# Maxima on 64 rows and a new order of a visit in the narrow cross-attention, half of the convolution on TensorE, and one stream of tiles in the sparse experts

**Profiler page.** One profiled execution on the slowest core, in us unless ns is written; L12 is line 12 of the kernel. 1 busy time (PEld: TensorE's weight loads), 2 busy tenths in 40 slices (PEclk: granted clock), 3 DMA queues, 4 the chain that ended last, 5 costly groups with the idle time before them and its releaser, 6 DMA issues. The chain is left out here.

```text
span 5217.2 us, 105214 instructions
## 1 busy us (share of the span) xinstructions
PE 4335.3 (83%) x41600; PEld 3396.4 (65%) x41676; DVE 3160.3 (61%) x5361; ACT 2315.9 (44%) x4075; POOL 1096.7 (21%) x813
## 2 busy tenths in 40 slices
PE   6999999999986337999977999998697999994167
PEld 4676767676753225888845788886485888884055
DVE  4777777777735664444343667765465667666833
ACT  2454545454523112444332666664334666662033
POOL 1334344444314420000030011100321011100022
PEclk9999999999987667999988999999798999997578
DMA  2111111111100003433100111110011111112075
GB/s 65 39 44 39 45 38 46 38 45 39 47 19 16 4 12 93 112 111 110 45 28 26 42 39 38 38 40 19 11 45 41 38 39 39 38 38 97 2 285 173
DMA packets 223148, 276.87 MB, mean 53 GB/s; under 512 B 34148, under 2 KB 192619, under 8 KB 221804
## 3 DMA queue, kind: packets, MB, share of 16 engines
q1 hardware_dynamic: 215820, 251.65, 16.3%
q0 software_dynamic: 6880, 18.85, 1.7%
HBM read 250.86 MB, written 29.88 MB: 54 GB/s over the span
## 5 line engine op out<-in xcount | busy, mean ns | idle before, releaser
L534 POOL TENSOR_TENSOR b_e_sum<-b_e_sum,b_e 128x1024 f32<-128x1024 f32 (+1 forms) x176 | 422.4, 2400 | 738.6 <-ACT b_e L740 738.6
L1247 DVE TENSOR_REDUCE b_max_parts<-b_maxima 128x4 f32<-128x1024 f32 (+1 forms) x448 | 497.7, 1111 | 112.0 <-PE b_maxima L1089 101.8
L839 DVE TENSOR_TENSOR b_eL<-b_e,b_eH 128x1024 fp32r<-128x1024 f32 (+1 forms) x208 | 446.0, 2144 | 120.5 <-ACT b_eH L743 119.1
L1216 ACT ACTIVATE b_e<-b_scores 128x1024 f32<-128x1024 f32 (+1 forms) x416 | 405.1, 1021 | 149.5 <-PE b_scores L1110 149.5
L740 ACT ACTIVATE b_e<-b_pair 128x1024 f32<-128x1024 f32 (+1 forms) x208 | 212.9, 1024 | 434.0 <-PE b_pair L603 434.0
L1259 DVE TENSOR_TENSOR b_e_of_both<-b_e 128x1024 f32<-128x1024 f32 x192 | 235.2, 1225 | 279.9 <-ACT b_e L1216 279.9
L792 DVE TENSOR_REDUCE b_max_parts<-b_pair 128x1 f32<-128x1024 f32 (+1 forms) x256 | 252.1, 987 | 209.9 <-PE b_pair L577 209.9
L603 PE MATMUL b_pair<-b_qH,b_kHX 128*128 128x512 f32 (+1 forms) x832 | 346.2, 416 | 5.0 <-DVE b_qS L807 2.6
L1062 PE MATMUL b_kv<-b_cX,b_w_hi 128*128 128x256 f32 (+1 forms) x896 | 260.4, 302 | 94.5 <-ACT b_values L1202 72.2
L1106 PE MATMUL b_scores<-b_q_of_pair,b_keys 32*128 32x128 f32 x6656 | 315.2, 301 | 8.8 <-ACT b_e L1216 7.5
L180 PE MATMUL b_proj<-w_out,feat_T 128*128 128x256 f32 (+1 forms) x528 | 144.2, 421 | 189.3 <-PEq L87 189.3
(11 more groups left out here) (542 smaller groups left out, 11724.1 us busy)
## 6 DMA issues: line engine op xcount, KB each, us to landing
b_raw<-in_ctx_tiles_dram SPq DMA_DIRECT2D x192, 256.0 KB, 2.8
b_raw<-in_ctx_tiles_dram SPq DMA_DIRECT2D x208, 224.0 KB, 2.5
b_w<-in_l_experts_dram SPq DMA_DIRECT2D x64, 384.0 KB, 10.8
b_ctx_for_stats<-in_ctok_dram SPq DMA_DIRECT2D x96, 193.0 KB, 2.5
b_ctx_tok<-in_ctok_dram SPq DMA_DIRECT2D x96, 192.0 KB, 2.7
b_xT<-in_ctxT_dram SPq DMA_DIRECT2D x48, 256.0 KB
slots_x<-zero_rows SPq DMA_DIRECT2D x94, 128.0 KB, 1.8
b_x_in<-slots_x SPq DMA_DIRECT2D x94, 128.0 KB, 2.9
```

The lines of the kernel that those rows point to most:

```text
L534: nc.gpsimd.tensor_tensor(es[0:KT[n], u, :], es[0:KT[n], u, :], e[0:KT[n], s, :], ALU.add).then_inc(es_added, 1)
L839: nc.vector.tensor_tensor(eL[r, s, :], e[r, s, :], eH[r, s, :].bitcast(F32), ALU.subtract).then_inc(eL_ready, 1)
L1216: nc.scalar.activation(e[0:n, s, o, :].rearrange("p (c r n) -> p r c n", c=KD, r=PAIRS), Q[0:n, :, o, :, :], ACT.Exp).then_inc(exp_done, 1)
L1247: nc.vector.tensor_reduce(mx[:, half * 4:half * 4 + 4, (v + ahead) % VISITS], M[:, :, :].rearrange("p x (y n) -> p (x y) n", y=2)[:, :, 0: ...
```

**Timings so far.**

- median of 3 runs: 5233.93 us (5224.27 to 5236.92)
- the profiled execution: its time, its span: 5219.0 us, 5217.2 us
- mean granted TensorE clock: 0.915
- busy in the span: PE 4335.3 us (83%), PEld 3396.4 (65%), DVE 3160.3 (61%), ACT 2315.9 (44%), POOL 1096.7 (21%)
- L1089 PE, the maxima: 1792 instructions, 255.4 us busy
- L1106 PE, the scores: 6656 instructions, 315.2 us busy
- L1247 DVE, the reduction of the maxima: 448 instructions, 497.7 us busy
- L2377 DVE, the taps of the convolution: 128 instructions, from 4835.1 to 4935.3 us

**Reference program.**

```python
# layers 6 and 9: cross-attention, N_HEADS = 16, HEAD = 16
q = split_heads(x @ w_q + b_q); k = split_heads(context @ w_k + b_k); v = split_heads(context @ w_v + b_v)
scores = q @ k.transpose(-1, -2) * HEAD ** -0.5
out = softmax(scores, axis=-1) @ v
x = x + merge_heads(out) @ w_o + b_o
# layer 10: y[t] = sum over s <= t of K[s] * x[t - s], for each of 256 features, then Gelu and a projection
K = 2 * real(sum over n of C_n * (exp(dt * A_n) - 1) / A_n * exp(dt * A_n * s))
# layer 11: per group of experts and per token, the best two of 32 experts
y = sum over the two of share * (silu(x @ wg_e) * (x @ wu_e)) @ wd_e
```

**Change tried.** In the narrow layers, each maxima product contracts 64 rows (its two heads' rows lie within them) instead of 128, in the order 0, 2, 1, 3, which alternates the two halves of the rows; the first half of the maxima comes before the scores and the second behind them; the projections move (keys before the pooled values, values last and one visit further ahead); ScalarE's split of the context comes first in its part of a visit; VectorE's order follows. The kernel of the state-space model forms only the real part in its last doubling. The convolution puts feature chunk 1 on TensorE, as 64 products with a diagonal matrix that ScalarE makes from a kernel column, accumulated in PSUM, and leaves chunk 0 on VectorE with two alternating accumulators and without a padded copy. The sparse experts run the 94 tiles of both groups through one pipeline, with 6 buffers instead of 4 for outputs and 4 spare expert buffers instead of 3.

```diff
--- before.py
+++ after.py
@@ -979,8 +979,8 @@
             for k in range(VISITS):
                 if c * VISITS + k < -9:
                     continue
+                yield from [(c, k, "m0"), (c, k, "m1")] * exists(c, k, 8)
                 yield from [(c, k, "shift")] * (k == 6 and -1 <= c < BATCH - 1)
-                yield from [(c, k, "m0"), (c, k, "m1")] * exists(c, k, 8)
 
         uses = Uses([x for c in range(-2, BATCH) for x in maxima_uses(c)], [], 0, [])
 
@@ -1085,10 +1085,11 @@
                         pe.wait_ge(qb_ready, i * 2 + (k + 1))
                     use_maxima(i, c, v, f"m{half}")
                     width = 2 * P if n_tiles(v, ahead) == 2 else LAST_TILE
-                    for j in range(4):
+                    for j in (0, 2, 1, 3):
+                        rows = slice(j // 2 * 64, (j // 2 + 1) * 64)
                         last = nc.tensor.matmul(M[:, j // 2, j % 2 * 2 * P:j % 2 * 2 * P + width],
-                                                qb[:, k % 2, (half * 4 + j) * P:(half * 4 + j + 1) * P],
-                                                kb[:, (v + ahead) % VISITS, half, 0:width], start=True, stop=True)
+                                                qb[rows, k % 2, (half * 4 + j) * P:(half * 4 + j + 1) * P],
+                                                kb[rows, (v + ahead) % VISITS, half, 0:width], start=True, stop=True)
                     last.then_inc(m_full, 1)
 
                 def scores(i, c, v):
@@ -1152,18 +1153,19 @@
                     last.then_inc(m_full, 1)
 
                 project_keys(0, -2, 5, 9)
+                project_values(0, -2, 5, 9)
 
                 def body(i, c, v):
+                    max_part(i, c, v, 8, 0)
                     if c >= 0:
                         scores(i, c, v)
-                        if c or v:
-                            pool_values(i, c, v, 1)
+                    max_part(i, c, v, 8, 1)
+                    project_keys(i, c, v, 10)
+                    if c >= 0 and (c or v):
+                        pool_values(i, c, v, 1)
                     if v == 6 and -1 <= c < BATCH - 1:
                         shift_rows(i, c, v)
-                    project_values(i, c, v, 9)
-                    max_part(i, c, v, 8, 0)
-                    project_keys(i, c, v, 10)
-                    max_part(i, c, v, 8, 1)
+                    project_values(i, c, v, 10)
 
                 each_visit(pe, body)
                 pool_values(0, BATCH, 0, 1)
@@ -1204,8 +1206,10 @@
                 split_context(0, -2, 5, 9)
                 split_context(0, -2, 5, 10)
                 keys_out(0, -2, 5, 9)
+                values_out(0, -2, 5, 9)
 
                 def body(i, c, v):
+                    split_context(i, c, v, 11)
                     if c >= 0:
                         s = slot(c, v, 0, 2)
                         act.wait_ge(q_full, visit(i, c, v) + 1)
@@ -1215,9 +1219,8 @@
                             n = keys_of(v, o)
                             nc.scalar.activation(e[0:n, s, o, :].rearrange("p (c r n) -> p r c n", c=KD, r=PAIRS),
                                                  Q[0:n, :, o, :, :], ACT.Exp).then_inc(exp_done, 1)
-                    values_out(i, c, v, 9)
-                    split_context(i, c, v, 11)
                     keys_out(i, c, v, 10)
+                    values_out(i, c, v, 10)
 
                 each_visit(act, body)
 
@@ -2314,15 +2317,17 @@
                 spare = (v[F], w[F], th[F], em1[F])
                 product(Vr[:, :, 0, :], Vi[:, :, 0, :], cre[F], cim[F], qr[F], qi[F], spare)
                 n = 1
-                while n < SEQ:
+                while 2 * n < SEQ:
                     yr, yi = (x[:, :, :].unsqueeze(2).to_broadcast([P, KD, n, N2]) for x in (zr, zi))
                     product(Vr[:, :, n:2 * n, :], Vi[:, :, n:2 * n, :], Vr[:, :, 0:n, :], Vi[:, :, 0:n, :], yr, yi,
                             [x[:, :, 0:n, :] for x in temps])
                     n *= 2
-                    if n < SEQ:
-
-                        product(u[F], qr[F], zr[F], zi[F], zr[F], zi[F], spare)
-                        together(nc.vector.tensor_copy(zr[F], u[F]), nc.vector.tensor_copy(zi[F], qr[F]))
+                    product(u[F], qr[F], zr[F], zi[F], zr[F], zi[F], spare)
+                    together(nc.vector.tensor_copy(zr[F], u[F]), nc.vector.tensor_copy(zi[F], qr[F]))
+                yr, yi = (x[:, :, :].unsqueeze(2).to_broadcast([P, KD, n, N2]) for x in (zr, zi))
+                together(nc.vector.tensor_tensor(temps[0][:, :, :, :], Vr[:, :, 0:n, :], yr, ALU.mult),
+                         nc.vector.tensor_tensor(temps[1][:, :, :, :], Vi[:, :, 0:n, :], yi, ALU.mult))
+                together(nc.vector.tensor_tensor(Vr[:, :, n:SEQ, :], temps[0][:, :, :, :], temps[1][:, :, :, :], ALU.subtract))
                 chain.step(nc.vector.tensor_reduce(kern[:, :, :], Vr[:, :, :, :], AX.X, ALU.add))
                 ts(kern[:, :, :], kern[:, :, :], 2.0, None, ALU.mult, ALU.bypass)
 
@@ -2333,10 +2338,15 @@
 def causal_convolution_block(nc, m, t, kern):
 
     ctx, sb, ps, sem = scope(nc, m)
+    DIAGS = 4
     with ctx:
-        xpad = sb("xpad", [P, KD, BATCH, 2 * SEQ])
-        y = sb("y", [P, KD, TOK])
-        loaded, padded, zeroed, summed, copied = (sem(x) for x in ("loaded", "padded", "zeroed", "summed", "copied"))
+        y = sb("y", [P, 2, TOK])
+        xs = sb("x_by_time", [P, SEQ, BATCH])
+        diag = sb("diagonals", [P, DIAGS, P])
+        y_ps = ps("y_ps", [P, SEQ, BATCH])
+        loaded, cleared = sem("loaded"), sem("cleared")
+        summed, joined = [sem(f"summed{k}") for k in range(2)], sem("joined")
+        by_time, diag_ready, multiplied = sem("by_time"), sem("diag_ready"), sem("multiplied")
         with engines_block(nc, m) as block:
 
             @block.sync
@@ -2347,35 +2357,51 @@
 
             @block.gpsimd
             def _(pool):
-                for c in range(KD):
-                    nc.gpsimd.memset(xpad[:, c, :, 0:SEQ], 0.0).then_inc(padded, 1)
-                nc.gpsimd.memset(y[:, :, :], 0.0).then_inc(zeroed, 1)
+                nc.gpsimd.memset(y[:, 1, :].rearrange("p (b n) -> p b n", b=BATCH)[:, :, 0:1], 0.0).then_inc(cleared, 1)
+
+            @block.tensor
+            def _(pe):
+                pe.wait_ge(by_time, 1)
+                half = SEQ // 2
+                for s in range(SEQ):
+                    pe.wait_ge(diag_ready, s + 1)
+                    for first in (0, half):
+                        a = max(first, s)
+                        if a >= first + half:
+                            continue
+                        last = nc.tensor.matmul(y_ps[:, a:first + half, :].rearrange("p n b -> p (n b)"), diag[:, s % DIAGS, :],
+                                                xs[:, a - s:first + half - s, :].rearrange("p n b -> p (n b)"),
+                                                start=(s == 0), stop=(s == first + half - 1))
+                    last.then_inc(multiplied, 1)
 
             @block.scalar
             def _(act):
-                for c in range(KD):
-                    nc.scalar.copy(xpad[:, c, :, SEQ:2 * SEQ], m.xnT[:, c, :].rearrange("p (b n) -> p b n", b=BATCH)).then_inc(copied, 1)
-                for c in range(KD):
-                    act.wait_ge(summed, KD * SEQ + 2)
-                    nc.scalar.activation(m.featT[:, c, :], y[:, c, :], ACT.Gelu)
+                nc.scalar.copy(xs[:, :, :], m.xnT[:, 1, :].rearrange("p (b n) -> p n b", b=BATCH)).then_inc(by_time, 1)
+                for s in range(SEQ):
+                    if s >= DIAGS:
+                        act.wait_ge(multiplied, s - DIAGS + 1)
+                    nc.scalar.activation(diag[:, s % DIAGS, :], m.ident[:, :], ACT.Copy, scale=kern[:, 1, s:s + 1]).then_inc(diag_ready, 1)
+                act.wait_ge(multiplied, SEQ)
+                nc.scalar.activation(m.featT[:, 1, :].rearrange("p (b n) -> p n b", b=BATCH), y_ps[:, :, :], ACT.Gelu)
+                act.wait_ge(joined, 1)
+                nc.scalar.activation(m.featT[:, 0, :], y[:, 0, :], ACT.Gelu)
 
             @block.vector
             def _(dve):
-                dve.sem_inc(summed, 2)
-                dve.wait_ge(copied, KD)
-                dve.wait_ge(padded, KD)
-                dve.wait_ge(zeroed, 1)
-                for first in range(0, SEQ, TAPS):
-
-                    reach = SEQ - first
-                    with dve.Fori(0, TAPS) as i:
-                        s = i + first
-                        for c in range(KD):
-                            dve.wait_ge(summed, s * KD + c + 1)
-                            hold_waits(dve, m)
-                            yc = y[:, c, :].rearrange("p (b n) -> p b n", b=BATCH)[:, :, first:SEQ]
-                            nc.vector.scalar_tensor_tensor(yc, xpad[:, c, :, bass.ds(SEQ - i, reach)],
-                                                           kern[:, c, bass.ds(s, 1)], yc, ALU.mult, ALU.add).then_inc(summed, 1)
```

(46 more changed lines are left out.)

**After the run.** Run time went down by 1.3%.

| | before | changed |
|---|---|---|
| median | 5229.1 us (4 runs, 5219.56 to 5236.92) | 5160.3 us (4 runs, 5157.31 to 5167.57) |
| ratio to before, 95% interval | 1 | 0.9871 (0.985 to 0.9893) |
| the profiled execution: its time, its span | 5219.0 us, 5217.2 us | 5167.57 us, 5165.7 us |

The kernel became 1.3% faster, 69 us by the medians. The two profiled executions lie 51.5 us apart, because that of before was its fastest run and that of the changed kernel its slowest: the stretches that the change doesn't touch differ by 7 us ahead of the first narrow stage and by 7 us between the two. Differences of stages are therefore taken inside a stage.

The account below looks back on a forecast made before the run. TensorE was taken to set the pace in the narrow stages (567.7 of 600 us busy), VectorE alone in the convolution. Savings of 78 + 36 + 7 + 9 = 130 us gave about 5104 us, range 5045 to 5165.

Parts of the forecast that it names:

- forecast 52 us: Outside the narrow attention: convolution 36 us less, shortened last doubling of the state-space kernel 7, sparse experts 9.
- they were to bring 78 us: Narrow cross-attention stages: net 0.35 us a visit over 224 visits, 78 us less.
- a per-visit gain of 0.35 us times 224 visits: Narrow stages: shorter maxima and less idle time, minus added tile-shape changes, net 0.35 us a visit, 78 us less.
- Halving the maxima gives 0.45 us a visit, three more changes of shape cost 0.3 us: Narrow stages: overlapping 64-row pairs save 0.45 us of 1.04 a visit; shape changes, from gaps of about 0.12 us, cost 0.3.
- Moving ScalarE's split ahead takes back half of the 0.36 us that TensorE idles in a visit: Narrow stages: TensorE idles most for ScalarE's copy; the earlier split should take back about half of 0.36 us a visit.
- forecast 36 and 7 us: Convolution from 107 us to about 71 by moving 64 taps to TensorE, 36 us less; shortened last doubling, 7 us less.
- where 56 were forecast: Convolution: TensorE's 64 taps, 33,280 columns of f32 at 1.7 ns a column at full clock, take 56 us.
- The rival in which TensorE keeps half its clock: Convolution: clock stays 0.50, products take 112 us, 15 us more; part of the 5367 us slower case (slower: chance 0.04).
- forecast 9 us: Sparse experts: one stream removes most of the 13.2 us between the groups' up-projections, last weights perhaps late; 9 us less.

**Why the time fell by 69 us and not by 130.**

The prediction was 5104 us with a range of 5045 to 5165; the time was 5160.3, inside the range by 5 us. The direction was right. The parts outside the narrow attention were right in sum (forecast 52 us, measured 48), though the sparse experts' share was not. The narrow stages were not: they were to bring 78 us and brought about 24. That the time still lies in the range is owed to the range's width, not to this part of the working.

**Main cause.** Of the changed kernel's gain, 48 us come from the convolution, the state-space kernel and the sparse experts: with the narrow stages put back to their old form and the rest changed, the kernel took 5184.7 us, against 5232.3 before and 5160.3 with all of the change. Within the narrow stages the change gained 60 us in the visits with scores (733 to 703 us in each of the two stages) and lost 40 us in the nine early visits of each, which run before any scores are computed (48.3 to 68.5 us). What held the gain down: the two halves of the maxima use one PSUM tile, and in the new order too little stands between them to cover VectorE's 1.23 us reduction of the first. With the key projection between the halves in the early visits alone, the kernel took 5129.0 us, and with it there in every visit 5050.0 us.

**The early visits: a term that the prediction put at nothing.** It took a per-visit gain of 0.35 us times 224 visits and never looked at the visits without scores, which gave back 40 us, the largest part of the 54 that were missing. There the second half stood directly behind the first and waited 1.33 us, a visit grew from 4.57 to 5.80 us, and the granted TensorE clock of the stretch was 0.63 instead of 0.83. With the keys between the halves the stretch took 50.7 us at clock 0.84, and the kernel was 31 us faster. The 64 rows had a part in it: with the maxima on 128 rows and the same waits the stretch took 62.9 and 63.9 us in the two stages, at clock 0.79 and 0.77, so 4 to 6 of the 20 us lost in a stage came with the narrower products.

**The visits with scores: 0.27 us a visit instead of 0.35.** The forecast was 0.45 us from shorter maxima, less 0.3 for changes of tile shape, and 0.2 of idle time: over the 112 visits of a stage, 17 us of busy time and 22 of idle time. Measured were 24 us of busy and 6 of idle time.

**"Halving the maxima gives 0.45 us a visit, three more changes of shape cost 0.3 us": the first size was right, the second somewhat low.** The same kernel with the maxima on 128 rows shows it: four products fill 0.61 us there and 0.39 with 64 rows, so the two halves together fell by 0.44 us, and 0.27 us of it went to changes of tile shape. That is for two of the three added changes; the third comes with the new order on either number of rows, and no run prices it alone. What remains is 0.17 us, in visits with two tiles that don't wait. Where the second half waits for VectorE it is hidden, and where the maxima have 65 columns it is nothing. With the maxima on 128 rows in the new order the kernel took 5167.9 us, 8 us from the changed one and inside the intervals: beside the new order the 64 rows are worth next to nothing. In the old order they were worth 32 us (5152.7 against 5184.7 us), and the order alone about 17 us (5167.9 against 5184.7; 24 us in the narrow stages of the traces), so the two gains don't add up: either alone did about as much as both, 24 us. The Trainium skill, "TensorEngine Tiling (Array Packing)", section "Key Properties", says that changing the tiling mode drains TensorE. The trace agrees, with the step from a 128-row to a 64-row product at 0.21 us where the step between two products of 128 rows was 0.12.

**"Moving ScalarE's split ahead takes back half of the 0.36 us that TensorE idles in a visit": a step that failed.** The wait for ScalarE did go, 24 us in 600. But TensorE's idle time stayed at 32 us in 600, now as waits for VectorE's reduction, in three of seven visits: behind the batch's sums, behind its small product, and in the visit whose scores have only one tile and are too short to cover the reduction. VectorE's work had been hidden behind the wait that was removed.

**One of the three waits was made by the change itself.** The new order moved VectorE's 128x128 product beside GpSimd's masking of queries, and it took 2.48 us instead of 0.29. With the keys between the halves in the early visits and the masking two visits later it took 0.29 us again, and the kernel took 5085.4 us, 39 us less by the ratios than without the later masking. The Trainium skill, "SBUF — State Buffer", section "Who interferes with whom", says that a VectorE instruction with two inputs in SBUF contends with a GpSimd instruction that reads SBUF, and that on trn2 a tensor_reduce doesn't. The traces agree: the product ended 0.16 us after GpSimd's, and 28 reductions of the maxima that ran beside the masking in the kernel before took 1.23 us, the same as the others.

**Convolution and state-space kernel: forecast 36 and 7 us, in the traces 39 and 7.** TensorE's 64 products of the half that it took over filled 60 us where 56 were forecast, and VectorE's half, 44 us busy, was hidden beside them. From the finished kernel column to the first product of the projection it went from 107.6 to 68.8 us; the last doubling went from 13.5 to 6.9 us. The rival in which TensorE keeps half its clock didn't come: its clock was 0.92 over the stage. (That rival was priced at 15 us more than before; by its own 112 us of products and the 15 us around them it would have been 127 against 107, so 20.)

**Sparse experts: forecast 9 us, in the traces about 1.** The prediction read the distance between two up-projections as 13.2 us, but the first of the two wasn't the last of its group: that one started at 5095.3 us, so the gap was 10.1 us. One stream made it 6.1, because the last expert's weights arrive late (a wait of 4.34 us on their transfer). After this stop TensorE ran at a granted clock of 0.72 for 12 us, against 0.86 at the same place before, and the second group took 78.4 us from its first to its last up-projection instead of 76.4. In all, from the first up-projection to the end it was 198.8 us before and 197.4 after.

**What stays open.** In the visits with scores the new order with 128 rows brought 27 us a stage (706.6 against 733.5), of which idle time explains 11 (46.5 to 35.9); the rest is a shorter busy time for the same instructions, and no run says why. That the early visits' lower clock goes with the waits is seen in the pair with and without the keys between the halves, and that it goes with the rows in the pair of 128 and 64; what in them lowers it is not shown. Whether 64 rows pay in the best order was not tried.

**What to carry to other kernels.**

When a change takes away the wait that an engine shows, look for the next engine in the same visit that has just been hidden by it: here the wait for ScalarE (24 us in 600) became one for VectorE (31 us in 600), and only 6 of the 22 us expected came back in each stage. Two products that fill one PSUM tile need work between them at least as long as the reduction that empties it, in every phase of the loop; price the start-up visits by themselves, since they can lack the work that covers the wait later. And before narrow tiles are put between products of other shapes, take the cost of each change of shape from the trace and count the changes.

**What the runs showed of the hardware.**

- Two products of 64 rows on different halves of the array overlap: they start 4 ns apart, and four of 256 columns in bf16 fill 0.39 us instead of 0.61. A change of shape between 64-row and 128-row products cost about 0.1 to 0.2 us each; of 0.44 us saved, 0.27 were spent so.
- The granted clock of TensorE fell in stretches with waits much shorter than the stretch. With waits of 1.3 and 0.9 us in each early visit it was 0.63 over 69 us, and products of 256 columns started 0.21 us apart at first and 0.12 us apart later; with the same waits and the maxima on 128 rows it was 0.79, and with the reduction covered 0.84. In 5 of the 26 visits with a wait of 1.03 us behind VectorE's slow product it was 0.64 to 0.66 over the 5 us that followed, and the visit took 1.6 us longer.
- A VectorE product of 128x128 with two SBUF inputs took 2.48 us beside a GpSimd product of 3.3 us and 0.29 us away from it, in each of the 12 and 13 instances of a 600 us window. GpSimd's product itself took 2.38 us in the kernel with the keys between the halves in every visit, and 3.3 us in the kernel before and the changed one; what slows it there isn't shown.
